# Eight-bit rounding in the second layer's feed-forward: two passes of VectorE in place of three

## The edit

The input is multiplied by its row's scale and ROUND is added in one instruction for each row tile; a second instruction subtracts ROUND, limits to 127 and writes bf16. The hidden activations are treated likewise, in two instructions for each row tile where there were three. The limit at -128 is gone (after scaling no value lies below -127), the limit at 127 comes after the rounding, the buffer `xr2` is gone, and the counts of steps fall from six to five.

```diff
-    XS, HS = 6, 6
+    XS, HS = 5, 5
@@
-        self.xr2 = st.sb("xr2", [128, QT, D])
@@
         v.wait_ge(xstep, XS * b + 3)
-        v.tensor_tensor(self.xr[:, :, :], nrm.xn[:, :, :], self.ascale[:, :].unsqueeze(2).to_broadcast([128, QT, D]),
-                        ALU.mult).then_inc(xstep, 1)
+        for t in range(QT):
+            r = v.tensor_scalar(self.xr[:, t, :], nrm.xn[:, t, :], self.ascale[:, t:t + 1], ROUND, ALU.mult, ALU.add)
+        r.then_inc(xstep, 1)
         yield
         v.wait_ge(xstep, XS * b + 4)
-        v.tensor_scalar(self.xr2[:, :, :], self.xr[:, :, :], 127.0, -128.0, ALU.min, ALU.max).then_inc(xstep, 1)
-        yield
-        v.wait_ge(xstep, XS * b + 5)
-        v.tensor_scalar(self.xq[:, :, :], self.xr2[:, :, :], ROUND, -ROUND, ALU.add, ALU.add).then_inc(self.xq_done, 1)
+        v.tensor_scalar(self.xq[:, :, :], self.xr[:, :, :], -ROUND, 127.0, ALU.add, ALU.min).then_inc(self.xq_done, 1)
@@
-        v.wait_ge(xstep, XS * b + 6)
+        v.wait_ge(xstep, XS * b + XS)
@@
             v.wait_ge(hstep, hs + 4)
-            v.tensor_scalar(hr[:, t, :], h[:, t, :], self.hscale[:, t:t + 1], 127.0, ALU.mult, ALU.min)\
+            v.tensor_scalar(hr[:, t, :], h[:, t, :], self.hscale[:, t:t + 1], ROUND, ALU.mult, ALU.add)\
                 .then_inc(hstep, 1)
             yield
             v.wait_ge(hstep, hs + 5)
-            v.tensor_scalar(hr[:, t, :], hr[:, t, :], -128.0, ROUND, ALU.max, ALU.add).then_inc(hstep, 1)
-            yield
-            v.wait_ge(hstep, hs + 6)
-            v.tensor_scalar(self.hq[:, t, :], hr[:, t, :], -ROUND, None, ALU.add).then_inc(self.hq_done, 1)
+            v.tensor_scalar(self.hq[:, t, :], hr[:, t, :], -ROUND, 127.0, ALU.add, ALU.min).then_inc(self.hq_done, 1)
             yield
```

## The computation

```python
def _L1_ffn_ref(x, w_gate, w_up, w_down):        # HIDDEN = 128, INNER = 512
    def _weight_quant(w):
        scale = 1.0 / jnp.clip(jnp.mean(jnp.abs(w)), 1e-05)
        wq = jnp.clip(jnp.round(w * scale), -1.0, 1.0) / scale
        return w + jax.lax.stop_gradient(wq - w)

    def _act_quant(x):
        scale = 127.0 / jnp.clip(jnp.max(jnp.abs(x), axis=-1, keepdims=True), 1e-05)
        xq = jnp.clip(jnp.round(x * scale), -128.0, 127.0) / scale
        return x + jax.lax.stop_gradient(xq - x)

    def _bitlinear(x, w):
        return jnp.einsum('bsi,oi->bso', _act_quant(x), _weight_quant(w))
    gate = jax.nn.silu(_bitlinear(x, w_gate))
    up = _bitlinear(x, w_up)
    return _bitlinear(gate * up, w_down)
```

## The kernel as it stood

| | |
|---|---|
| time, median of 3 runs | 2357.04 us (2350.61 to 2359.57) |
| the profiled execution | 2355.59 us, its span 2353.7 us |
| TensorE busy | 1939.4 us (82%) |
| VectorE busy | 1512.3 us (64%) |
| ScalarE busy | 1024.9 us (44%) |
| GpSimd busy | 938.0 us (40%) |

### One profiled run, no edit

One profiled execution on the slowest core, in us unless ns is written; L12 is line 12 of the kernel. 1 busy time (PEld: TensorE's weight loads), 2 busy tenths in 40 slices (PEclk: granted clock), 3 DMA queues, 4 the chain that ended last, 5 costly groups with the idle time before them and its releaser, 6 DMA issues. The chain is left out here.

```text
span 2353.7 us, 40749 instructions
## 1 busy us (share of the span) xinstructions
PE 1939.4 (82%) x12992; PEld 1320.9 (56%) x12996; DVE 1512.3 (64%) x4034; ACT 1024.9 (44%) x2637; POOL 938.0 (40%) x1405
## 2 busy tenths in 40 slices
PE   5998569999578943999999886766997899999955
PEld 2554347888466522665675554554565565656544
DVE  5674757777488987666667657767774464554650
ACT  2564345555343322447447455322343545454621
POOL 3451245666341300554445442113564243342534
PEclk7899669999889965999999997988999999999967
DMA  1000610111220000000000000000000000000042
GB/s 40 2 1 1 283 57 15 22 19 21 42 125 1 1 1 0 1 1 0 0 0 1 1 1 1 1 0 1 1 2 6 1 1 0 0 0 0 0 138 75
DMA packets 34639, 50.81 MB, mean 22 GB/s; under 512 B 3289, under 2 KB 29017, under 8 KB 33856
## 3 DMA queue, kind: packets, MB, share of 16 engines
q1 hardware_dynamic: 26352, 40.73, 5.0%
q0 software_dynamic: 8144, 8.27, 2.0%
HBM read 39.00 MB, written 10.06 MB: 21 GB/s over the span
## 5 line engine op out<-in xcount | busy, mean ns | idle before, releaser
L3282 ACT ACTIVATE l3x_lane_p<-l3x_lane_s,l3x_lane_nmax 128x192 f32<-128x192 f32 (+1 forms) x256 | 118.9, 472 | 111.7 <-DVE l3x_lane_nmax L3340 111.7
L3129 POOL TENSOR_TENSOR l3x_lane_pc<-l3x_lane_p,l3x_lane_rec 128x128 f32<-128x128 f32 x128 | 51.1, 399 | 245.9 <-DVE l3x_lane_rec L3347 244.6
L337 POOL TENSOR_TENSOR l2a_lane_p<-l2a_lane_p,l2a_lane_weight 128x512 f32<-128x512 f32 (+1 forms) x128 | 105.8, 826 | 108.3 <-DVE l2a_lane_weight L673 105.2
L573 ACT ACTIVATE l2a_lane_p<-l2a_lane_r,l2a_lane_nmax 128x128 f32<-128x128 f32 (+1 forms) x256 | 105.8, 429 | 43.4 <-DVE l2a_lane_nmax L661 43.4
L1153 DVE TENSOR_REDUCE l0a_nmax<-l0a_first 128x2 f32<-128x512 f32 x128 | 82.4, 687 | 39.8 <-PE l0a_first L943 37.8
L435 PE MATMUL l2a_lane_r<-l2a_lane_kbd,l2a_lane_q 128*128 128x256 f32 (+1 forms) x256 | 107.6, 506 | 0.0
L3130 POOL TENSOR_TENSOR l3x_lane_p<-l3x_lane_p,l3x_lane_rec 128x512 f32<-128x512 f32 (+1 forms) x128 | 105.7, 826 | 0.0
L3340 DVE TENSOR_REDUCE l3x_lane_nmax<-l3x_lane_s 128x2 f32<-128x640 f32 (+1 forms) x128 | 87.8, 687 | 24.0 <-PE l3x_lane_s L3193 23.4
L3189 PE MATMUL l3x_lane_s<-l3x_lane_k,l3x_lane_q 64*128 64x320 f32 (+1 forms) x512 | 89.9, 428 | 10.3 <-ACT l3x_lane_p L3282 8.5
L943 PE MATMUL l0a_first<-l0a_km,l0a_q 32*128 32x512 f32 x256 | 94.2, 739 | 0.8 <-DVE l0a_nmax L1153 0.8
L393 PE MATMUL l2a_lane_r<-l2a_lane_xnT,L_attn_weights 128*128 128x256 f32 x384 | 91.9, 395 | 0.0
(11 more groups left out here) (805 smaller groups left out, 5734.1 us busy)
## 6 DMA issues: line engine op xcount, KB each, us to landing
L_ffn_weights<-L_ffn SPq DMA_DIRECT2D x1, 13435.0 KB, 36.0
l3f_w<-L_ffn_W SPq DMA_DIRECT2D x16, 256.0 KB, 6.0
L_attn_weights<-L_attn SPq DMA_DIRECT2D x1, 2449.0 KB, 12.0
L_xattn_weights<-L_xattn SPq DMA_DIRECT2D x1, 2114.0 KB, 18.2
L_ffn_weights<-L_ffn SPq DMA_DIRECT2D x16, 128.0 KB, 3.7
l0f_rows<-l0f_act SPq DMA_DIRECT2D x1, 1056.0 KB, 5.5
l0f_rowv<-L_ffn SPq DMA_DIRECT2D x1, 1024.0 KB, 4.6
l0f_acc<-sb_x SPq DMA_DIRECT2D x1, 1024.0 KB, 5.4
```

What stands on the lines that cost most here:

```text
L337: pool.tensor_tensor(P[:, :, 0:n], P[:, :, 0:n], by[:, i % self.PR, :].unsqueeze(2).to_broadcast([128, 2, n]), ALU.mult).then_inc(self.p_d ...
L573: e = act.activation(self.P[m][:, hh, 0:n], R.bank(k)[:, hh * S:hh * S + n], ACT.Exp, bias=self.nmax[:, m, hh:hh + 1], accum_out=self.sums ...
L3282: e = act.activation(self.P[m][:, hh, :, :].rearrange("p t k -> p (t k)")[:, 0:n], self.scores[:, hh * 512:hh * 512 + n], ACT.Exp, bias=se ...
```

## On the chip

About level: a run takes 0.41% less time than it did.

| | before | changed |
|---|---|---|
| median | 2355.31 us (2345.55 to 2359.57) | 2343.54 us (2340.2 to 2349.94) |
| ratio to before, 95% interval | | 0.9959 [0.994, 0.9978] |
| span of the profiled execution | 2353.7 us | 2348.1 us |

The kernel became 0.41% faster, with an interval of 0.22% to 0.60%; of 2355.3 us that is 9.7 us, between 5 and 14.

A forecast was written before the change was run, and what follows sets the result against it. The prediction took the ring of VectorE, TensorE and ScalarE in the second layer's feed-forward to bound the stage. Hidden activations 5.4 us plus input 1.1 us gave 6.5 us off 2357.0, so 2350.5 us, range 2343 to 2358.

The forecast's parts named there:

- ring: Second layer's feed-forward: VectorE, TensorE and ScalarE release each other in turn, so a shorter rounding moves all forward; 6.5 us.
- hidden term: Rounding of hidden activations: one constant pair of 0.67 us removed, 4 rounds of 2 row tiles, 5.4 us.
- input term: Input rounding: four 128-column instructions of 0.80 us replace 1.08 us, saving 0.28 us in each of 4 rounds, 1.1 us.
- The sum: Hidden activations and input together in the second layer's feed-forward: 6.5 us of 2357.0, 0.28%, all on the path.
- no slack: VectorE's idle time in the second layer's feed-forward, busy 72.0 of 90 us, was claimed not to be spare.
- The way to a slower kernel: Attention behind the stage: TensorE's full clock returning 15 us later loses about 13 us, kernel 2364 us; over 0.5% slower 0.03.

The follow-up runs named there:

- the kernel with eight passes more: Changed kernel plus eight value-preserving VectorE limit passes over each row tile's 512 hidden columns, between the rounding's two passes; ratio to before 1.0146 [1.0115, 1.0177].
- the eight profiles: Before, changed (twice), hidden activations alone, input alone, extra pass behind and inside the rounding, eight passes more; stages 83.4 to 127.2 us.

## Afterwards

### Why the prediction was right, and which of its terms were off

**The main cause.** The kernel became faster because VectorE runs one pass less over the 512 hidden columns, 0.67 us for a pair of tiles, in front of every handover of a rounded tile to TensorE. The prediction said that the passes of the rounding lie on a ring: VectorE's rounded tile releases TensorE's transposes, these release ScalarE's copy and then its gate, and the gate releases VectorE's next product; so a pass taken from it comes off whole. That held. The ring stands in the kernel before in these groups (busy time and mean ns, then the engine's idle time in front of them and what ended it):

```profile
L2377 ACT ACTIVATE l1f_lane_hqT<-l1f_lane_tps 128x512 bf16<-128x512 bf16 x16 | 9.1, 596 | 40.9 <-PE l1f_lane_tps L2354 40.4
L2420 DVE SCALAR_TENSOR_TENSOR l1f_lane_h<-l1f_lane_ups,l1f_lane_back,l1f_lane_gate 128x512 f32<-128x512 f32 x16 | 12.0, 751 | 9.0 <-ACT l1f_lane_gate L2381 8.7
L2450 DVE SCALAR_TENSOR_TENSOR sb_x<-l1f_lane_yps,l1f_lane_back,sb_x 128x128 f32 x16 | 4.9, 346 | 4.3 <-PE l1f_lane_yps L2362 4.3
```

The prediction told only the half of the ring that starts at the first row tile of a round. Behind the second tile no gate of the same round is left: there VectorE waits for the down product, which needs the copies of the same transposes, before it can add to `x` (4.3 us of idle, the last line). The pass came off there as well. With two passes on the hidden activations alone a round of the stage went from 21.23 to 19.91 us, 1.32 us for two pairs, one for each row tile. The pass was on the path and not merely on a busy engine: with one more pass put behind the rounding, VectorE worked 71.33 us in the stage and the stage took 83.43 us; with the same pass put inside the rounding, VectorE worked 71.36 us and the stage took 89.35 us.

**The size of the hidden term.** Forecast was 0.67 us for each of eight tile pairs, 5.4 us. Measured are 0.66 us a pair (1.32 / 2), 5.3 us in all, and 0.67 us a pair in the kernel with eight passes more, where eight pairs took 5.36 us.

**The size of the input term.** Forecast was that four instructions of 128 columns, each with a scale per row, take 0.80 us a round in place of 1.08 us, a saving of 0.28 us. They took 0.79 us, and with the input changed alone a round went from 21.24 to 20.95 us, by 0.29 us. The number of instructions on the input did not fall: product, limit and rounding were three for each lane, and two scalings and a rounding are three again. They are cheaper because the product of two tensors is gone: over 256 columns it took 422 ns, the limit with two constants over the same columns 286 ns. A pass with two constants took 419 ns over 512 columns, so it costs 0.52 ns a column and 153 ns besides; if the product has the same 153 ns, its columns cost 1.05 ns each, twice as much (an estimate from these three durations). The Trainium skill, "VectorE: DVE Perf Modes", section "The perf-mode tier table (the rule you actually need)", gives fp32 data in SBUF a double rate for `tensor_scalar` and the single rate for `tensor_tensor`; the estimate agrees with that.

**The sum.** 6.5 us were forecast, 1.62 a round. With TensorE's clock at its low level throughout the two middle rounds, a second profile of the changed kernel showed 1.62 and 1.63 us off them, and 6.7 us off the stage (its last round, with a mean clock of 0.58, lost 1.78). The first profile showed 7.1 us off. The term that the sum lacked is a spell of higher clock: in its second round a multiplication of 512 columns went from 0.63 to 0.38 us, and that round took 19.08 us where the same code at the low clock took 19.62, 0.5 us less. It does not belong to the change, since the same kernel had it in one profile there and not in the other. The stage itself, from VectorE's first moments to those of the next stage, ran from 848.7 to 939.2 us before the change, somewhat longer than the 853 to 938 us that the prediction read; no term rests on these bounds.

**The whole time.** Forecast were 2350.5 us and 0.28%. The first comparison gave 2343.54 us and a ratio of 0.9959 [0.994, 0.9978], 9.7 us; the stage accounts for 7.1 us, 0.30%, which lies in the interval. A second comparison gave 2348.69 us beside 2354.13 and a ratio of 0.997 [0.9954, 0.9986]. No gain outside the stage was found: behind it the eight profiles took between 1414.5 and 1417.9 us whatever the number of passes, and what came in front of it varied by 16.5 us between profiles, more than twice what the change is worth. Most of these 16.5 us arise in the first layer's self-attention, far ahead of the change: VectorE begins the last tile of its output (`l0a_o`) between 219.7 and 234.2 us, and from there to the changed stage all eight profiles take 614.2 to 618.7 us. Why that attention varies stays open. The first median lay 7.0 us under the forecast and only 0.5 us inside the range. Of the 7.0 us, 1.7 come from the kernel before, whose median fell from 2357.04 to 2355.31 us with more runs, and 0.6 from the stage; the rest no trace explains. That this median still fell into the range is in part luck; the second one lay 1.8 us from the forecast.

**A statement that was too broad.** The prediction called VectorE's idle time in the stage "no slack". For a pass of the rounding that is right, since the wait for the gate moves with it (1.64 us with the extra pass inside the rounding as without it). For work that the ring does not need there was room: the extra pass behind the rounding shrank that wait to 0.98 us and cost nothing.

**The way to a slower kernel** that the prediction named, a full clock that comes back 15 us later in the attention behind, did not happen, and no run shows its price of 13 us. The mean granted clock was 0.54 in the first 10 us behind the stage before the change and 0.66 in the changed kernel, and 1.00 in both for the next 20 us. A smaller loss of that kind did occur: between 30 and 40 us behind the stage the clock was 1.00 before and 0.66 in the changed kernel's first profile, and what follows the stage took 1414.5 and 1416.7 us. It does not belong to the change: in the second profile of the same code the clock was 1.00 there, and that part took 1415.0 us. All six profiles with 0.66 in these 10 us took 1416.2 us or more behind the stage; that the clock is the cause was not tested.

### What to carry to other kernels

On an engine that waits and works in turn, price a removed pass by the distance between the starts of neighbouring passes (here 0.67 us for a pair, though each instruction lasts 0.42 us), and count it in full only if the next engine waits for the result; the same pass put behind the handover cost nothing. Before counting instructions, look at their kind: three instructions in place of three still saved 0.29 us a round, because one was a product of two tensors. Where whole times vary more than the change is worth, cut the trace at the stage and compare round with round at the same granted clock.

### What the runs showed of the hardware

- TensorE's clock rose for a short spell in the middle of a stage that runs at 0.50 for the most part, the lower of the two levels (1.2 GHz). In the changed kernel's first profile it did so between a multiplication at 876.95 us (0.63 us) and one at 880.29 us (0.38 us), with an idle wait of 2.47 us between. In the second profile of the same code the wait at this place was 2.58 us, and the multiplication behind it still took 0.63 us. The second round's mean was 0.67 in the first profile and 0.50 in the second; it was 0.59 with the hidden activations changed alone and 0.67 with the extra pass behind the rounding. In these second rounds the spell gave 0.4 to 0.5 us.
- A spell of higher clock can also give nothing: before the change the third round had a mean of 0.56 and took 21.23 us, as the second with 0.52 took 21.24.
- VectorE's passes of 512 columns, two lanes in turn, started 0.335 us apart (5.36 us for sixteen) while each lasted 0.42 us in the records, so neighbours overlap by some 0.08 us. A scale per row in place of a constant added 0.06 us (479 and 419 ns).
